# The four parts of a layer norm, ordered step by step on VectorE and ScalarE

**Trace summary.** The page is one execution under the profiler, slowest core; times in us unless marked ns, Lnnn a source line. Parts: engine busy times, 40 slices in busy tenths (PEclk is TensorE's granted clock), DMA queues, the critical chain, the costliest instruction groups (busy, mean ns, idle before and its releaser), DMA issues.

```text
span 4742.7 us, 67151 instructions
## 1 busy us (share of the span) xinstructions
PE 2646.2 (56%) x16419; PEld 1867.2 (39%) x16461; DVE 2909.2 (61%) x6145; ACT 1567.6 (33%) x3978; POOL 2141.3 (45%) x2162
## 2 busy tenths in 40 slices
PE   5630666666664854332222223466666664955999
PEld 2230555555552432122222223455555553334222
DVE  7997666666666535375667756566666666435454
ACT  1110555555553322000000001455555553411554
POOL 1000777777771001377777770577777773000000
PEclk9855555555556856655555555555555555955999
DMA  4002111111110000432222220211111110000000
GB/s 137 0 2 24 8 8 8 8 8 8 8 8 2 7 18 10 119 94 85 80 87 86 88 82 17 16 8 8 8 8 8 8 8 4 6 5 18 1 1 18
DMA packets 142662, 133.96 MB, mean 28 GB/s; under 512 B 86504, under 2 KB 122088, under 8 KB 141528
## 3 DMA queue, kind: packets, MB, share of 16 engines
q0 software_dynamic: 75776, 91.03, 10.6%
q1 hardware_dynamic: 66776, 41.58, 3.8%
HBM read 102.71 MB, written 21.36 MB: 26 GB/s over the span
## 4 chain that ended last, share of the span: by engine, by line
PE 42%; DVE 17%; POOL 16%; issue 11%; ACT 9%; SPq 1%; DMA 1%; DVEq 1%; POOLq 0%; ACTq 0%
PE ps L944 16%; POOL ARENA L1436 12%; PE ps L1210 4%; PE ps L928 4%; PE ps L1242 4%; PE ps L935 3%; POOL got_s L588 3%; ACT Y L875 2%; ACT T L875 2%; ACT T L880 2%; ACT Y L880 2%; DVE ARENA L702 2%; DVE ARENA L703 2%; PE ps L1215 1%; SPq L1418 1%
## 5 line engine op out<-in xcount | busy, mean ns | idle before, releaser
L588 POOL DMA_INDIRECT got_s<-tab_s,idx_s x1504 | 1419.1, 944 | 583.1 <-issue 495.5
L1436 POOL DMA_INDIRECT ARENA<-quads,idx_q x576 | 679.3, 1179 | 276.3 <-issue 268.1
L871 ACT ACTIVATE ARENA<-ARENA,lo_s 128x128 bf16<-128x128 f32 x1504 | 480.5, 390 | 35.0 <-ACT lo_s L867 0.4
L944 PE MATMUL ps<-T 128*128 128x160 f32 x1504 | 466.3, 491 | 5.5 <-DVE T L803 5.5
L944 PE MATMUL ps<-Y 128*128 128x160 f32 x1504 | 462.8, 489 | 3.5 <-DVE Y L803 3.3
L1147 DVE TENSOR_TENSOR ARENA<-ARENA,ps 128x512 f32<-128x512 f32 x390 | 250.5, 684 | 267.6 <-ACT ARENA L1178 267.5
L1596 PE MATMUL ps<-ident,ARENA 128*128 128x128 f32 x256 | 69.6, 427 | 597.7 <-DVE ARENA L1507 597.7
L944 PEld LDWEIGHTS ps<-T 128*128 128x128 f32 x1504 | 395.4, 331 | 5.9 <-issue 5.8
L944 PEld LDWEIGHTS ps<-Y 128*128 128x128 f32 x1504 | 392.5, 328 | 4.2 <-issue 4.2
L1503 DVE TENSOR_TENSOR ARENA<-ARENA,ps 128x2304 f32<-128x2304 f32 x64 | 163.6, 2556 | 294.4 <-DMA ARENA<-quads,idx_q 294.4
L1178 ACT ACTIVATE ARENA<-ps,cols 128x512 f32<-128x512 f32 x390 | 246.6, 683 | 268.2 <-PE ps L1210 267.9
(11 more groups left out here) (396 smaller groups left out, 5390.7 us busy)
## 6 DMA issues: line engine op xcount, KB each, us to landing
got_s<-tab_s,idx_s POOLq DMA_INDIRECT x1504
quads<-zerob SPq DMA_DIRECT2D x1, 9344.0 KB, 37.6
ARENA<-quads,idx_q POOLq DMA_INDIRECT x576, 2.7
BIG<-BIG SPq DMA_DIRECT2D x4, 2048.0 KB, 11.8
quads<-Y SPq DMA_DIRECT2D x128, 64.0 KB, 1.7
X<-in_x_tok SPq DMA_DIRECT2D x1, 2048.0 KB, 8.4
ARENA<-in_L_src SPq DMA_DIRECT2D x2, 1024.0 KB, 9.1
out_tok<-X SPq DMA_DIRECT2D x1, 2048.0 KB, 6.3
```

The costliest lines, as they stand in the source:

```text
L588: nc.gpsimd.indirect_dma_start(got_s[s][:, t, :], None, tab_s, bass.IndirectOffsetOnAxis(idx_s[s][:, t:t + 1].bitcast(U32), 0)).then_inc(s ...
L871: nc.scalar.activation(apart[:, t, :], iota_lo, ACT.Abs, bias=lo_s[s][:, t:t + 1], scale=-1.0).then_inc(sem(f"apart_ready{l}"), 1)
L944: mm = nc.tensor.matmul(ps[4 + q % 2][:, 0:HI * ROW_S], lo_hot[s][:, t, :], spread[s][:, t].rearrange("q i f -> q (i f)"), start=False, st ...
L1436: nc.gpsimd.indirect_dma_start(got_q[s][:, k, :, :].rearrange("q d c -> q (d c)"), None, quads, bass.IndirectOffsetOnAxis(idx_q[s][:, k:k ...
```

**Old kernel.**

| | before |
|---|---|
| time, median of 3 | 4741.74 us (4740.17 to 4746.07) |
| the profiled execution's own time | 4744.49 us |
| its span in the trace | 4742.7 us |
| VectorE busy | 2909.2 us (61%) |
| TensorE matmuls busy | 2646.2 us (56%) |
| GpSimd busy | 2141.3 us (45%) |
| ScalarE busy | 1567.6 us (33%) |
| VectorE, subtract of a 64-channel part (L318), 32 times | 39.2 us, 1225 ns each |
| ScalarE, copies of the transposed groups (L397), 96 times | 55.2 us busy, 136.9 us idle before them |

**Reference program.**

```python
x: (8, 64, 32, 32) float32              # 8192 tokens of 64 channels
def norm(x, eps):                       # per token, over the channels
    m = mean(x); v = mean((x - m) ** 2)
    return (x - m) / sqrt(v + eps)

# layer 0: x += binary_conv(norm(x));        x += mixture(gat_scores(norm(x)), x)    # GAT on 262144 edges
# layer 1: x += channel_gate(mean over pixels of norm(x)) * norm(x)
#          x += layernorm(experts(norm(x)))  # routed by the mean over pixels
# layer 2: x += batchnorm(deform_conv(norm(x)));  x += mixture(gat_scores(norm(x)), x)
# layer 3: x += zca(norm(x));                x += mixture(gates(norm(x)))
# the two GAT parts hold one more norm each, over 16 values per token; layer 1 one more over 64
```

**Patch.** Both engines do each step for all four parts before the next step. VectorE: four times centre, four times variance, four times scale. ScalarE: four squares, four roots, then the copies of all four parts. Instructions, tiles, semaphores and their counts stay.

```diff
@@ dve_norm
-            centre(0)
-            for c in range(PARTS):
-                if c + 1 < PARTS:
-                    centre(c + 1)
-                variance(c)
-                if c:
-                    scale(c - 1)
-            scale(PARTS - 1)
+            for step in (centre, variance, scale):
+                for c in range(PARTS):
+                    step(c)
             dve.wait_ge(sem("y_ready"), done + PARTS)
@@ act_norm
-            square(0)
-            for c in range(PARTS):
-                if c + 1 < PARTS:
-                    square(c + 1)
-                root(c)
-                if copies and c >= 2:
-                    copies(c - 2)
-            if copies:
-                copies(PARTS - 2)
-                copies(PARTS - 1)
+            for step in (square, root, copies):
+                for c in range(PARTS):
+                    if step:
+                        step(c)
```

**After the run.** Run time stayed within half a per cent, up by 0.24%.

| | before | after |
|---|---|---|
| median of 16 runs each | 4743.65 us (4739.80 to 4746.86) | 4754.16 us (4750.08 to 4759.39) |
| ratio of the runs | | 1.0024, 95% interval 1.0016 to 1.0032 |
| the profiled execution's own time | 4744.49 us | 4756.26 us |
| its span | 4742.7 us | 4754.5 us |

The kernel is slower by 10.5 us, or by 0.24%. Lines behind the norms stand 11 lower in the new file: L1258 is now L1247, L385 L374, L397 L386, L747 L736, L1254 L1243; L349 is L344 and L354 is L349.

A forecast was written before the change was run, and what follows sets the result against it. The prediction took VectorE to bound the inside of a norm, with TensorE's lateness paid where the next step waits for it. Terms 3.5 + 7.2 - 1.3 = +9.4 us gave 4751.1 us, range 4747 to 4755.

The forecast's parts named there:

- The pooling of layer 1: Norm feeding layer 1's pooling: a start 5.26 us later absorbs TensorE's 1.72 us gap before its last 96 matmuls; +3.5 us.
- The three turns: Turning in layer 2's GAT, layer 1's experts and layer 3's gates: third group starts 2.4 us later; together +7.2 us.
- The rival for the turns: At three turns: first groups keep waiting for their copies, each pays 5.26 us, time 4759.7 us; no own chance given.
- The gain in layer 0's GAT: Layer 0's GAT: VectorE's wait for a root behind ScalarE's copies goes, and the later turning is hidden; -1.3 us.
- everything else was set to zero: Deformable convolution and the rest of the kernel: they use whole norms, so their change is zero.
- The five priced terms: Layer 1's pooling +3.5 us, three turns 3 x 2.4 = +7.2 us, layer 0's GAT -1.3 us; sum +9.4 us.
- Deformable convolution: Deformable part: it uses whole norms, so the new order changes its time by zero.

**Why the prediction missed a result whose mechanism it had.**

The prediction put the time at +9.4 us, a hair under the bound of 0.2%, and called "within 0.2%" the likelier outcome (0.51 to 0.46). Measured were +10.5 us, 0.24%, with an interval of 0.16% to 0.32% that excludes no change.

**The main cause.** The step-by-step order adds no work; it makes the first of a norm's four parts ready one centring (2.60 us) and two variances (2 x 1.33 us) later, 5.26 us in all, and TensorE, which follows the parts, starts late. That costs time in four norms, where VectorE then waits for TensorE and nothing hides the wait: those of layer 1's pooling, of layer 1's experts, of layer 2's GAT and of layer 3's gates. Together they grew by 10.4 us, and a gain of 1.4 us in layer 0's GAT stands against it. With the interleaved order put back in those four norms alone the kernel took 4745.02 us beside 4747.31 us of before (ratio 0.9996, 0.9987 to 1.0005), and each of the four stages returned to its old length to 0.01 us. With the new order in those four alone it took 4757.40 us, ratio 1.0020. This is shown.

**The pooling of layer 1: +3.5 us forecast, +3.36 us measured** (27.86 to 31.22 us). The step was that the delay of 5.26 us swallows a gap of 1.72 us in TensorE's matmuls and the rest is paid. It held: the matmuls now run as one piece of 13.78 us. With the first part only 2.60 us late the stage paid 0.78 us; 2.60 - 1.72 = 0.88 us.

**The three turns: +2.4 us each forecast, +2.34, +2.36 and +2.35 us measured.** The step was that the old order wasted part of TensorE's early start, since two PSUM banks hold two groups and the third had to wait until ScalarE reached its copies, behind the third root. It held, and two runs show it from both sides. With the first part 2.60 us late and the copies where they were, the turns paid 0.08, 0.01 and 0.00 us, and the wait for the copy fell from 2.82 to 0.22 us. With VectorE untouched and only ScalarE's copies put behind all four roots, the turns paid 2.67 to 2.77 us, and that wait rose to 5.58 us.

**The rival for the turns didn't happen.** It was that the third group goes on waiting for its copy in the new order, so that each turn pays all of 5.26 us, 4759.7 us in all. The trace after has the first 12 transposes in one run of 2.84 us with no such wait.

**The gain in layer 0's GAT: -1.3 us forecast, -1.41 us measured** (22.91 to 21.50 us). VectorE waited 1.31 us for the last root, which stood behind the first part's copies on ScalarE. VectorE goes on with edge work there and doesn't wait for the turn.

**The step that failed is the last one: everything else was set to zero, and the sum was laid against a bound only 0.1 us above it.** The five priced terms came to +9.0 us in the traces. The stages set to zero did not repeat themselves to better than 1 to 3 us: in this pair of executions they changed by +0.37, +0.33, +1.31, +1.78, -1.72, -0.84, -0.11 and +1.67 us, +2.8 us together. The reason given for the zeros, that the other parts use whole norms, spoke of the norms alone and left out how the expert and mixture stages behind them vary with TensorE's granted clock. In the profiled run with only the seven other norms reordered, layer 1's experts took 155.58 us in place of 152.63, though the norm ahead of them was as before; the run with the four norms reordered had 154.28. The traces show that the granted clock took another course in each: in the three stretches of 4 us from 36 us behind the start of the experts' stage it was 0.68, 0.89 and 0.96 before, 0.50, 0.50 and 0.75 in the changed kernel, and 0.63, 0.50 and 0.59 with the seven other norms reordered. The last mixture shows such a difference close to its start. Here are 20 us of TensorE in the last mixture, from 40 us behind the start of that stage, before (engine columns are busy us and instructions; the sixth value is the granted clock as a share of 2.4 GHz):

```profile
4392.68:4396.68 4.00, 3.55 (x32) 2.67 (x30) 0.00 (x0) 3.72 (x4) 0.00 (x0) 0.54 0.00 0
4396.68:4400.68 4.00, 1.94 (x26) 1.44 (x27) 0.00 (x0) 3.96 (x5) 0.00 (x0) 1.00 0.00 0
4400.68:4404.68 4.00, 3.75 (x16) 1.16 (x17) 1.99 (x4) 3.58 (x5) 0.00 (x0) 1.00 0.00 0
4404.68:4412.68 8.00, 8.00 (x31) 2.08 (x31) 4.03 (x7) 3.79 (x6) 0.00 (x0) 1.00 0.01 3
```

and the same stretches of the stage after:

```profile
4402.80:4406.80 4.00, 3.55 (x32) 2.70 (x30) 0.00 (x0) 3.71 (x4) 0.00 (x0) 0.50 0.00 0
4406.80:4410.80 4.00, 2.24 (x25) 1.62 (x25) 0.00 (x0) 3.85 (x5) 0.00 (x0) 0.88 0.00 0
4410.80:4414.80 4.00, 3.99 (x9) 0.92 (x9) 1.28 (x2) 2.43 (x3) 0.00 (x0) 0.57 0.00 0
4414.80:4422.80 8.00, 8.00 (x33) 2.28 (x31) 3.86 (x6) 3.79 (x6) 0.00 (x0) 1.00 0.00 0
```

The clock rose, fell back to 0.57 for one stretch in which TensorE did 9 matmuls in place of 16, and rose again. (Values between 0.50 and 1.00 are means of stretches that hold both levels.) The stage took 384.89 in place of 383.22 us. With ScalarE's copies alone moved, the last mixture had the same dip (0.88, then 0.57) and 384.90 us; with the new order in the four followed norms there was no dip and it took 383.03 us, although its norm and turning took as long as in the changed kernel (61.75 and 61.76 us). So a late turn alone doesn't bring this +1.67 us.

**Deformable convolution: zero forecast, and zero held on the path, but not because the norm is used whole.** TensorE turns this norm by parts too, and VectorE's first work behind the turn came 1.79 us later within the stage, as the wait of 23.11 us became one of 24.88. It came 1.78 us later with only the seven other norms reordered, this one among them, and as early as before with only the four reordered. The delay was hidden: VectorE had the first indices written at 1946.8 us before, and GpSimd's first gather, which in the code also waits for the stores of the whole normed tensor, began 19.7 us later, at 1966.54. In the changed kernel that slack was 17.4 us (1956.7 to 1974.09).

**The sum itself hung on a few hundredths of a microsecond.** For the length of two groups the prediction took 1.85 us where its row has 1.89. With 1.89 each turn is 2.44 us, the sum is +9.55 us, and that lies above the bound of 9.48 us.

**What stays open:** whether the change also shifts these stages on average. The medians are 10.5 us apart and the priced terms make 9.0; the interval of the ratio (7.6 to 15.2 us) holds both. In the experts' stage the three profiled runs with late turns (the changed kernel, the four norms reordered, the copies alone moved) took 154.41, 154.28 and 154.40 us with nearly the same course of the clock. Of the three with the turn on time, two took 152.63 and 152.69 us, again with one course, and the third took 155.58. With one execution of each this neither shows nor excludes a systematic part; that would take profiles of many executions. The forecast of the difference was within 1.1 us; the choice of "no change" was wrong, and with a sum on the bound the priced steps could not have carried it either way.

**What to carry to other kernels.**

When one engine makes parts and another follows them, reordering the maker's steps at equal work moves the first part, not the last: price it as the delay of the first part, less the slack that the follower has (a gap between parts, or a bank that waits for a copy), and only where somebody then waits for the follower and nothing else ends later still. Look at both entrances of a two-bank hand-over: the maker's first part and the emptying engine's first copy; here a delay of 2.60 us cost nothing at the turns, and one of 5.26 us cost 2.35. And leave in the sum, and in the range, what the untouched stages do from run to run: here 1 to 3 us for one expert stage, as much as a whole term.

**What the hardware showed that I had not expected.**

The moment at which the granted clock rises, and whether it falls back soon after, can differ between executions in which TensorE has done the same work. In the last mixture TensorE begins from a stop, with the clock at 0.50. Up to 44 us behind the start of the stage the work was the same in both traces, 32 matmuls in the last 4 us. Before the change the clock was at 1.00 from there on; in the changed kernel it stayed at 0.51 for one microsecond more, from 4406.80 to 4407.80 us. In the two microseconds after that TensorE was busy 0.62 us each, then not at all for one, and the clock fell to the lower level, 0.50 (1.2 GHz), from 4411.80 to 4413.80 us. Before the change TensorE was as lightly loaded (0.60, 0.63, 0.61 and 0.11 us busy in four microseconds) and the clock stayed at 1.00. The larger busy time in the changed kernel's stretch (2.24 us in place of 1.94) isn't more work: it holds 25 matmuls in place of 26, and one microsecond of it ran at the lower level. The stage was 1.67 us longer with the dip. The Trainium skill (page "TensorE: Matmul & The Clock Gate", section "HAM oscillation — how this bites in real kernels") tells of kernels in which TensorE's idle spells between bursts make the clock swing between its two levels; these rows agree that it swings.
